# A graph network of four layers on one Trainium2 core: the value products in runs of four units, and the order of calls laid out around them

**Profiler page.** One profiled execution on the slowest core, in us unless ns is written; L12 is line 12 of the kernel. 1 busy time (PEld: TensorE's weight loads), 2 busy tenths in 40 slices (PEclk: granted clock), 3 DMA queues, 4 the chain that ended last, 5 costly groups with the idle time before them and its releaser, 6 DMA issues.

```text
span 1309.9 us, 33911 instructions
## 1 busy us (share of the span) xinstructions
PE 1195.8 (91%) x10419; PEld 856.4 (65%) x10419; DVE 1105.0 (84%) x4729; ACT 1109.4 (85%) x3673; POOL 979.7 (75%) x1260
## 2 busy tenths in 40 slices
PE   6789999999999999999999999999999999997756
PEld 4456776677667776666676766776677766775532
DVE  3557899999999999999999999999999999988742
ACT  3368999999999999999999999999999999988742
POOL 2458788888888888888878888888878888876531
PEclk9999999999999999999999999999999999999878
DMA  4255555566555565566555555565655655544210
GB/s 127 49 137 145 130 138 139 136 148 162 150 137 136 130 162 136 128 158 162 137 131 136 147 143 140 140 162 148 140 136 127 162 136 131 154 130 130 66 33 32
DMA packets 314212, 172.56 MB, mean 132 GB/s; under 512 B 213296, under 2 KB 297520, under 8 KB 314032
## 3 DMA queue, kind: packets, MB, share of 16 engines
q1 hardware_dynamic: 314032, 170.39, 51.9%
HBM read 69.67 MB, written 50.33 MB: 92 GB/s over the span
## 4 chain that ended last, share of the span: by engine, by line
PE 35%; ACT 34%; DVE 11%; issue 10%; POOL 7%; DMA 2%; SPq 0%; POOLq 0%; ACTq 0%; DVEq 0%
PE R L495 18%; ACT h L730 14%; ACT probs L805 9%; PE PT L583 4%; PE R L636 4%; PE O L495 3%; ACT att L840 3%; DVE att2b L1167 3%; POOL rstd L1300 2%; POOL h_part_high L1314 2%; ACT hp L718 2%; DVE attT_low L1131 2%; PE R L631 1%; DMA hT_low<-h_part_low 1%; ACT q L724 1%
## 5 line engine op out<-in xcount | busy, mean ns | idle before, releaser
L805 ACT ACTIVATE probs<-scores,negmax 128x128 f32<-128x128 f32 x1024 | 396.5, 393 | 47.3 <-DVE negmax L1112 47.2
L1394 POOL TENSOR_TENSOR probs<-probs,rsums 128x512 f32<-128x512 f32 x256 | 267.4, 1045 | 43.0 <-DVE rsums L1122 43.0
L730 ACT ACTIVATE h<-x,shift,rstd 128x256 f32<-128x256 f32 x512 | 264.7, 590 | 32.0 <-POOL shift L1302 32.0
L1112 DVE CUSTOM_DVE_ANT_0 scores<-S,mask 128x128 f32<-128x128 f32 x1024 | 234.3, 285 | 8.0 <-PE S L574 3.1
L1316 POOL TENSOR_TENSOR h_part_low<-h,h_part_high 128x1024 f16<-128x1024 f32 x96 | 205.1, 2137 | 5.5 <-issue 0.2
L805 ACT ACTIVATION_READ_ACCUMULATOR probs<-scores,negmax 128x1 f32 x1024 | 198.3, 194 | 0.0
L1025 DVE BATCH_NORM_STATS2 stats<-x 128x6 f32<-128x256 f32 x512 | 185.2, 414 | 9.4 <-DMA x<-in_x 4.9
L1314 POOL CAST h_part_high<-h 128x1024 f16<-128x1024 f32 x96 | 99.4, 1036 | 92.5 <-ACT h L730 92.5
L583 PE MATMUL PT<-ident,probs 128*128 128x128 f32 x1024 | 157.9, 277 | 5.9 <-POOL probs L1394 3.7
L583 PEld LDWEIGHTS PT<-ident,probs 128*128 128x128 f32 x1024 | 119.4, 144 | 24.6 <-issue 10.6
L1300 POOL TENSOR_TENSOR rstd<-veps,minus_half 128x4 f32<-128x4 f32 x128 | 129.4, 1011 | 0.0
(11 more groups left out here) (184 smaller groups left out, 3614.4 us busy)
## 6 DMA issues: line engine op xcount, KB each, us to landing
k_stack<-k_spill SPq DMA_DIRECT2D x192, 128.0 KB, 2.8
q_stack<-q_spill SPq DMA_DIRECT2D x192, 128.0 KB, 2.9
x<-in_x SPq DMA_DIRECT2D x32, 512.0 KB, 4.4
k_spill<-k SPq DMA_DIRECT2D x64, 256.0 KB, 3.2
q_spill<-q SPq DMA_DIRECT2D x64, 256.0 KB, 2.3
out<-x SPq DMA_DIRECT2D x32, 512.0 KB, 3.2
hT_high<-h_part_high SPq DMA_TRANSPOSE x96, 3.2
hT_low<-h_part_low SPq DMA_TRANSPOSE x96, 3.2
```

The lines of the kernel that those rows point to most:

```text
L730: activation(h[n][:, b, :], x[:, b, :], ACT.Relu, bias=shift[n][:, b:b + 1], scale=rstd[n][:, b:b + 1]).then_inc(h_ready[n].sem, 1)
L805: last = activation(probs[:, u % 4, h, :], scores1[:, u % 2, h, :], ACT.Exp, scale=-1.0, bias=negmax[:, u, h:h + 1], accum_out=sums[:, u, ...
L1112: last = v.tensor_tensor_reduce(scores1[:, u % 2, h, :], S.tensor[:, h * N:(h + 1) * N], mask1[:], -1.0, BIG, ALU.add, ALU.min, negmax[:, ...
L1394: p.tensor_tensor(probs[:, u % 4, :, :], probs[:, u % 4, :, :], rsums[:, u, :].unsqueeze(2).to_broadcast([P, HQ, N]), ALU.mult)\
```

**Timings so far.**

| | us |
|---|---|
| median of 3 executions (lowest to highest) | 1314.06 (1308.71 to 1314.17) |
| the profiled execution | 1311.73 |
| its span in the profile | 1309.9 |
| TensorE matmul busy, whole span | 1195.8 (91%) |
| VectorE / ScalarE / GpSimd busy, whole span | 1105.0 (84%) / 1109.4 (85%) / 979.7 (75%) |
| TensorE busy in the 200 us from 700 to 900 | 191.54 |
| VectorE / ScalarE / GpSimd busy in the same 200 us | 183.64 / 183.67 / 164.26 |

**Task.**

```python
h = jnp.maximum(_layernorm(x, axis=-1), 0.0)
x = x + L0(h, adj, Wq, Wk, Wv)        # rel = adj.T * (q k^T), rows divided by their norm; rel @ v
h = jnp.maximum(_layernorm(x, axis=-1), 0.0)
x = x + L1(h, adj, Wq, bq, ..., Wo, bo)
#   scores = einsum('bqhd,bkhd->bhqk', q, k) / sqrt(32) + (1 - adj) * -1e9     (8 heads of 32)
#   attn = softmax(scores); out = einsum('bhqk,bkhd->bqhd', attn, v); out @ Wo + bo
h = jnp.maximum(_layernorm(x, axis=-1), 0.0)
x = x + L2(h, W, a, beta, adj)
#   e = leaky_relu(s1 + s2^T) * adj; att = softmax(e); elu(att @ hW + beta * hW)
h = jnp.maximum(_layernorm(x, axis=-1), 0.0)
x = x + L3(h, adj, adj, b)            # max over features of adj @ h, plus b, relu
```

**Modification.** The value products of a half's four units are issued in one run (16 products of f32, 32 recorded matmuls) in place of two runs of two units. For this `probsT` holds all 8 units of a group in place of 4; the space comes from two tiles of layer 2, `e_masked` and `att2b`, whose contents are now written in place over `e_leaky` and `att2`, with one more wait in `softmax2`. The lists of calls of all five engines are laid out anew: on TensorE the runs stand behind the fourth and the eighth turned unit, the transposes of layer 2's weights (`layer2` step 5) move from ahead of `scores(g2, 2)` to behind the layer 0 product that follows it, and `queries(g1, 0)` moves from four calls to eight calls behind the keys product of the same bank. ScalarE runs `softmax2` at the end of an iteration. In the diff the lists stand in the order TensorE, ScalarE, VectorE. The lists of the DMA queue and of GpSimd, which the cut leaves out, change in the same manner: loads, turns and spills in another order, and `bias`, `residual3` and the probabilities in other slots.

```diff
         rsums = sb("rsums", [P, UNITS, HQ])
-        probsT = sb("probsT", [P, 4, HQ, N])
+        probsT = sb("probsT", [P, UNITS, HQ, N])
         attT1 = pair("attT1", [P, C, COLS])
...
         e_leaky = sb("e_leaky", [P, GB, N])
-        e_masked = sb("e_masked", [P, GB, N])
         max2, negmax2, sum2, rsum2 = (sb(n, [P, GB]) for n in ("max2", "negmax2", "sum2", "rsum2"))
         att2 = sb("att2", [P, GB, N])
-        att2b = sb("att2b", [P, GB, N])
         att2T = sb("att2T", [P, GB, N])
...
             @for_group
-            def weigh_values(g, pair_):
-
-                units = (2 * pair_, 2 * pair_ + 1)
-                if units[0] % GB == 0:
-                    fill(PV, g, units[0] // GB)
-                pe.wait_ge(PT.drained.sem, PT.drained.at(g, units[-1] + 1))
-                if pair_ == 0:
+            def weigh_values(g, m):
+
+                fill(PV, g, m)
+                pe.wait_ge(PT.drained.sem, PT.drained.at(g, (m + 1) * GB))
+                if m == 0:
                     for n in range(2):
                         pe.wait_ge(R1[n].drained.sem, R1[n].drained.at(g, 3))
-                for u in units:
-                    m, b = divmod(u, GB)
+                for b in range(GB):
                     for h in range(HQ):
                         last = mm(PV.tensor[h * HD:(h + 1) * HD, b * N:(b + 1) * N],
-                                  v1[g.parity][:, b, m * P + h * HD:m * P + (h + 1) * HD], probsT[:, u % 4, h, :],
+                                  v1[g.parity][:, b, m * P + h * HD:m * P + (h + 1) * HD], probsT[:, m * GB + b, h, :],
                                   start=True, stop=True, tile_position=(0, h * HD))
-                if b == GB - 1:
-                    last.then_inc(PV.filled.sem, 1)
+                last.then_inc(PV.filled.sem, 1)
...
                     for b in range(GB):
-                        last = transpose(R2.tensor[:, b * N:(b + 1) * N], att2b[:, b, :], ident[:])
+                        last = transpose(R2.tensor[:, b * N:(b + 1) * N], att2[:, b, :], ident[:])
                     last.then_inc(R2.filled.sem, 1)
...
                 g0, g1, g2, g3, g4, g5 = (i.ahead(-lag) for lag in range(LAST + 1))
-                layer2(g4, 1)
                 layer0(g1, 7)
-                weigh_values(g3, 1)
                 layer2(g4, 2)
+                weigh_values(g3, 0)
                 scores(g3, 7)
+                layer2(g4, 3)
                 turn_probs(g3, 4)
-                layer2(g4, 3)
                 queries(g2, 1)
+                turn_probs(g3, 5)
                 layer2(g4, 4)
-                turn_probs(g3, 5)
-                values(g2, 0)
+
+                scores(g2, 0)
                 turn_probs(g3, 6)
-
-                scores(g2, 0)
                 layer0(g0, 0)
                 turn_probs(g3, 7)
-                weigh_values(g3, 2)
+                values(g2, 0)
                 scores(g2, 1)
-                weigh_values(g3, 3)
+                weigh_values(g3, 1)
+                layer0(g0, 1)
                 values(g2, 1)
-                layer0(g0, 1)
                 project_out(g3, 0)
-                layer2(g4, 5)
...
                 layer0(g0, 2)
+                layer2(g4, 5)
                 project_out(g3, 1)
...
                 turn_probs(g2, 0)
+
+                scores(g2, 3)
                 layer0(g0, 3)
                 layer2(g4, 7)
-
-                scores(g2, 3)
                 keys(g1, 0)
...
                 scores(g2, 4)
+                keys(g1, 1)
+                layer0(g0, 5)
+                layer3(g4, 0)
+
+                scores(g2, 5)
                 queries(g1, 0)
-                keys(g1, 1)
-                layer3(g4, 0)
-
-                scores(g2, 5)
-                layer0(g0, 5)
-                turn_probs(g2, 2)
                 layer3(g4, 1)
-
-                scores(g2, 6)
                 layer0(g0, 6)
                 layer2(g3, 0)
-                weigh_values(g2, 0)
+                turn_probs(g2, 2)
+
+                scores(g2, 6)
+                layer2(g3, 1)
                 turn_probs(g2, 3)
...
             def probs_out(g, u):
-                copy_out(PT, g, u, probsT[:, u % 4, :, :].rearrange("p h n -> p (h n)"))
+                copy_out(PT, g, u, probsT[:, u, :, :].rearrange("p h n -> p (h n)"))
...
                 act.wait_ge(negmax2_ready.sem, negmax2_ready.at(g, 1))
+
+                if counts(R2.filled.at(g.ahead(-1), 6)):
+                    act.wait_ge(R2.filled.sem, R2.filled.at(g.ahead(-1), 6))
                 for b in range(GB):
-                    last = activation(att2[:, b, :], e_masked[:, b, :], ACT.Exp, bias=negmax2[:, b:b + 1],
+                    last = activation(att2[:, b, :], e_leaky[:, b, :], ACT.Exp, bias=negmax2[:, b:b + 1],
                                       accum_out=sum2[:, b:b + 1])
...
                 g0, g1, g2, g3, g4, g5 = (i.ahead(-lag) for lag in range(LAST + 1))
+                attention_out(g4, 1)
                 norm1(g2, 0)
-                layer0(g1, 0)
-                softmax2(g5, 0)
-                attention_out(g4, 1)
+                layer0(g1, 1)
                 exps(g3, 0)
-                layer0(g1, 1)
...
                 layer2(g5, 5)
+                values(g3, 0)
+                layer2(g5, 6)
                 exps(g3, 2)
-                layer2(g5, 6)
-                values(g3, 0)
-                probs_out(g3, 0)
                 layer0(g1, 3)
...
                 norm2(g4, 0)
+                probs_out(g3, 0)
                 keys(g2, 0)
...
                 norm3(g5, 0)
+
+                exps(g3, 4)
                 queries(g2, 0)
-
-                exps(g3, 4)
-                keys(g2, 1)
-                probs_out(g3, 2)
                 norm0(g0, 0)
                 layer2(g4, 0)
+                probs_out(g3, 2)
+                keys(g2, 1)
+                layer2(g4, 1)
                 exps(g3, 5)
-                layer2(g4, 1)
+                layer2(g4, 2)
                 exps(g3, 6)
-                layer2(g4, 2)
+                layer2(g4, 3)
+                probs_out(g3, 4)
+
+                exps(g3, 7)
                 attention_out(g3, 0)
-                probs_out(g3, 4)
-                layer2(g4, 3)
-
-                exps(g3, 7)
                 layer2(g4, 4)
+                probs_out(g3, 6)
                 queries(g2, 1)
-                probs_out(g3, 6)
+                layer0(g0, 0)
+                softmax2(g4, 0)
...
             def probs_out(g, u):
-                copy_out(PT, g, u, probsT[:, u % 4, :, :].rearrange("p h n -> p (h n)"))
+                copy_out(PT, g, u, probsT[:, u, :, :].rearrange("p h n -> p (h n)"))
...
                 for b in range(GB):
-                    last = v.tensor_tensor_reduce(e_masked[:, b, :], e_leaky[:, b, :], adj_sb[:], 1.0, -3.4e38,
+                    last = v.tensor_tensor_reduce(e_leaky[:, b, :], e_leaky[:, b, :], adj_sb[:], 1.0, -3.4e38,
                                                   ALU.mult, ALU.max, max2[:, b:b + 1])
...
                 for b in range(GB):
-                    last = v.scalar_tensor_tensor(att2b[:, b, :], att2[:, b, :], rsum2[:, b:b + 1], beta_eye[:],
+                    last = v.scalar_tensor_tensor(att2[:, b, :], att2[:, b, :], rsum2[:, b:b + 1], beta_eye[:],
                                                   ALU.mult, ALU.add)
...
                 elu(g5, 0)
-                invert_sums(g3, 1)
+                elu(g5, 1)
                 maxima(g3, 3)
-                elu(g5, 1)
+                values(g3, 1)
+                norm0(g0, 0)
+
+                maxima(g3, 4)
                 keys(g2, 0)
-                values(g3, 1)
-
-                maxima(g3, 4)
                 invert_sums(g3, 2)
-                norm0(g0, 0)
+                layer0(g1, 5)
+                layer3(g5, 0)
+                probs_out(g3, 1)
                 invert_sums(g3, 3)
-                probs_out(g3, 1)
-                layer3(g5, 0)
                 maxima(g3, 5)
+                layer3(g5, 1)
                 queries(g2, 0)
-                layer0(g1, 5)
-                layer3(g5, 1)
                 invert_sums(g3, 4)
-
-                maxima(g3, 6)
                 layer0(g1, 6)
                 probs_out(g3, 3)
+
+                maxima(g3, 6)
                 keys(g2, 1)
...
                 layer0(g1, 7)
+
+                maxima(g3, 7)
                 invert_sums(g3, 6)
-
-                maxima(g3, 7)
+                norm1(g1, 0)
+                probs_out(g3, 5)
+                invert_sums(g3, 7)
+
+                maxima(g2, 0)
                 attention_out(g3, 0)
-                norm1(g1, 0)
-                invert_sums(g3, 7)
-                probs_out(g3, 5)
                 layer2(g4, 0)
-
-                maxima(g2, 0)
                 probs_out(g3, 7)
+                layer0(g0, 0)
                 queries(g2, 1)
-                layer0(g0, 0)
...
                 weights2(g4, 0)
```

(45 more changed lines are left out.)

**Estimate beforehand.** The prediction took TensorE to bound the kernel in the steady stretch. Fewer run boundaries (15 us) and saved waits (11 us) gave 26 us in all, so 1288 us, range 1264 to 1318.

**Effect.** New time over old: 1.0295, so slower.

The changed kernel takes 1351.05 us (median of 4 executions, 1349.73 to 1355.14) against 1313.96 before: slower by 2.95%, ratio 1.0295, 95% interval 1.0277 to 1.0313. The span of the profiled execution grew from 1309.9 to 1348.4 us.

What follows compares the result with a forecast made beforehand.

Steps and rivals of the forecast that it cites:

- TensorE sets the pace: In the steady stretch from 700 to 900 us TensorE, busy 191.54 of 200 us, bounds the kernel; ScalarE and VectorE have little slack.
- Two fewer starts and ends of a run: On TensorE's value products, two fewer boundaries, about 0.14 plus 0.09 us each, save 0.46 us an iteration, 15 us in all.
- Two waits of 1.45 us: Waits behind TensorE's queries product (0.82 us) and layer 2's weight transposes (0.63) go; three quarters return, leaving 11 us saved.
- The rival: First run waits for fourth unit's copy, queued behind VectorE's maxima: about 1 us an iteration, 1331 us; slower given chance 0.15.

**Why the prediction was wrong.**

The forecast was 1288 us, faster; the kernel takes 1351 us. The main cause: the new order of calls, not the merged run, brings most of the loss. With the merged runs alone, in the old order, the kernel took 1322 us, 9 us over the kernel before; the new order adds 29 us. Of these, some 15 us come from one instruction: GpSimd's 2.35 us addition of the bias was moved beside VectorE's masking of layer 2's scores and holds it, so that it ends only behind the addition, for 1.24 us an iteration. With that masking given one input from SBUF in place of two, and nothing moved, the changed kernel took 1335.6 us. Some 10 us more arise while the pipeline fills: the first output projection comes at 126.2 us, with the merged runs alone at 116.3. What is left, 3 us, lies in the drain; the part between takes 1055.7 us without the hold, with the merged runs alone 1058.3.

Step by step, as the prediction put it:

- *TensorE sets the pace, since it is busy 191.5 of 200 us.* This is the step that failed, and the rest hangs on it. With the merged runs alone an iteration of the old order held 0.45 us less work of TensorE and took 0.3 us longer. With 0.65 us of idle matmuls added to TensorE in each of 30 iterations, where it waited for a copy, the changed kernel took 1349 us, no longer than without. Busy time of 96% says how little an engine idles, not that its work is what the others wait for. ScalarE and VectorE were at 92%, and the runs fit loops through all of them of nearly the same length, in which a saving on TensorE turns into waiting; no run shows such a loop by itself.
- *Two fewer starts and ends of a run save 0.46 us an iteration, 15 us.* The size was nearly right on TensorE: two runs of 32 take 2.02 us where four of 16 took 2.33, and the score product between two runs has lost 0.08 us, 0.39 us together. The sum counted a shortened score product for both merges, though only one stood between two runs. None of it reached the end: with the merged runs alone the run waited 0.65 us for its last copy, and a product that a run used to cover waited 0.5 us.
- *Two waits of 1.45 us go, and three quarters of them come back.* Both went, and more than all of them came back: TensorE's idle time rose from 1.59 to 2.37 us an iteration. The fraction had no row behind it. The queries product was moved four calls later to escape one wait, and the queue's new list puts a transposing transfer of layer 0's rows ahead of that of the queries to `q_stack`, behind which the next scores stand: in one iteration the queries lay ready in memory at 713.33 us, the rows' transfer was issued at 714.37 and the queries' at 715.66. The scores waited 13.9 us in 800. With the queue's old list that transfer was issued at once and the wait went, though the kernel took 1381 us.
- *The rival: a copy on VectorE delays a run, 1331 us.* The kind of wait was right, the run and the size were not: the second run waits for unit 7, 11.4 us in 800 or 0.54 us an iteration in place of one, and the reason was the held masking ahead of the copy; with the masking of one input the wait was gone.
- *What the sum left out.* It put at nothing that a moved call can lengthen another engine's instruction, which is the 15 us above. And it multiplied an iteration by 32. The fill and the drain gave 20 of the 38.5 us of span. There one group's latency counts, and a list laid out for the full pipeline can make ScalarE wait for a young group while an older one stands behind it: with one copy of the second group put back behind the first group's norm, the first projection came 3 us earlier, and the time was 1348.4 us. The other 8 us of the fill are not traced to a call.

On the hold, the trace shows two instructions that end together: the addition at 684.96 us and the masking at 685.11. The Trainium skill, SBUF — State Buffer, "Who interferes with whom", states that a VectorE instruction with two SBUF inputs and a GpSimd instruction that reads SBUF exclude each other for the whole of the one that started first, and that `tensor_reduce` never contends on this chip. By that rule the masking would wait and the plain maximum would not, and the traces agree: up to 2.23 us for the first, 0.28 us at most for the second.

What stays open: which loop sets the remaining 37.2 us. Undoing single parts of the new order, the queue's list, ScalarE's copy of unit 0 or GpSimd's addition, made it slower (1381, 1376 and 1427 us), so the lists depend on one another and a part's worth cannot be read from undoing it alone. In the last two the granted clock fell as well, to 0.99 and 0.94 from 300 to 1100 us, where the change has 1.00. A mended order was not tried.

**What to carry to other kernels.**

When four engines are over 80% busy in lockstep, test which one sets the period before pricing a change by it: some idle work added to an engine shows in one run whether its time counts at that place. Compare the durations of each instruction before and after, not only the waits: an instruction held by another engine is counted as busy and stands in no list of waits. Its maximum gives it away (2.23 us beside a median of 0.28), or, where it is held every time, its median in another trace (0.56 us against 0.35). Before a long GpSimd instruction moves in a list, see which VectorE instructions with two SBUF inputs will run beside it.

**What the runs showed of the hardware.**

The held maskings of VectorE ended 0.15 us after GpSimd's addition, all 29 of them, and the held scalings of layer 2's weights in the kernel before 0.14 us after GpSimd's. Cutting GpSimd's instruction of 2.35 us into four of 0.73 did not lessen the hold: it was 38.5 us in all against 37.7, spread over 82 maskings instead of 29. The other way round, after the change GpSimd's reciprocal root took 1.49 us in place of 1.01 in 28 of 118 cases from 100 to 1260 us, where a VectorE instruction of 0.69 us with two SBUF inputs ran beside it; before it took 1.02 at most in the same stretch.
